# Eight-core transformer block: first loads recut, query stack loaded 16 rows at a time, and a new step order

### Which function is being tuned?

```python
# x (4, 1024, 256); D = 256, 16 heads of 16, hidden 1024; proj1 (1024, 256), proj2 (256, 1024)
def _layernorm(x, axis=-1, eps=1e-05):
    m = jnp.mean(x, axis=axis, keepdims=True)
    v = jnp.var(x, axis=axis, keepdims=True)
    return (x - m) / jnp.sqrt(v + eps)

def _L0_attn_ref(x, Wq_sem, Wk_sem, Wq_geo, Wk_geo, Wv, Wo):
    q_sem, k_sem = _split_heads(x @ Wq_sem.T, H), _split_heads(x @ Wk_sem.T, H)
    q_geo, k_geo = _rope(_split_heads(x @ Wq_geo.T, H)), _rope(_split_heads(x @ Wk_geo.T, H))
    v = _split_heads(x @ Wv.T, H)
    q, k = jnp.concatenate([q_sem, q_geo], -1), jnp.concatenate([k_sem, k_geo], -1)
    scores = jnp.einsum('bhqd,bhkd->bhqk', q, k) * scale
    scores = jnp.where(causal, scores, jnp.finfo(jnp.float32).min)
    attn = jax.nn.softmax(scores, axis=-1)
    out = jnp.einsum('bhqk,bhkd->bhqd', attn, v)
    return out.transpose(0, 2, 1, 3).reshape(B, S, ATTN_DIM) @ Wo.T

def _L0_ffn_ref(x, proj1, proj1_bias, proj2, proj2_bias, gate_w):
    h = jax.nn.gelu(jnp.einsum('lne,he->lnh', x, proj1) + proj1_bias, approximate=False)
    return jnp.einsum('lnh,eh->lne', h, proj2) + proj2_bias

x = x + 0.5 * _L0_ffn_ref(_layernorm(x), ...)
x = x + _L0_attn_ref(_layernorm(x), ...)
x = x + 0.5 * _L0_ffn_ref(_layernorm(x), ...)
```

### Which lines change?

The first weight is loaded in four pieces instead of two, the second in two pieces instead of one, and both come ahead of the tokens of tiles 4 to 7. The bias `b1` is issued by ScalarE's queue, and `b2` has its own semaphore and its own step `half_bias`. The loads of the query stack were a transfer for each part of the queries, with the part repeated by a broadcast; they are one transfer per 16 rows, six instead of three. `down 0 0` waits for each half of the second weight by itself. And the order of the steps is new throughout:

```diff
@@ -102,39 +102,41 @@
 NQK = 4
 
 
+W1, W2 = 4, 2
+
+
 
 
 
 
 ORDER_TEXT = """
-    stats 0-1, norm 0-1, weight 0, transpose 0-1, stats 2-3, norm 2-3, weight 1-2, up 0 0-1, base 0, transpose 2,
-    up 0 2, base 1, up 0 3, transpose 3, up 0 4, constants, up 0 5-7, base 2-3, up 1 0, weight 3-5, down 0 0 0-1,
-    down 0 1 0-1, down 0 2 0, stats 4, down 0 2 1, down 0 3 0-1, norm 4, stats 5, up 1 1-2, norm 5, up 1 3,
-    transpose 4, up 1 4-5, transpose 5, up 1 6-7, qkv 0 0, mask_rows, parts 0 0, qkv 0 1-2, parts 0 1,
-    down 1 0 0-1, down 1 1 0-1, qkv 0 3, parts 0 2, stats 6, parts 0 3, down 1 2 0-1, down 1 3 0, load_keys 0 0,
-    down 1 3 1, stats 7, norm 6-7, values 0 0-1, load_queries 0 0, transpose 6-7, load_keys 0 1, maxima 0 0-1,
-    qkv 1 0, load_queries 0 1, parts 1 0, qkv 1 1, values 1 0, qkv 1 2, values 1 1, maxima 0 2-5, parts 1 1,
-    qkv 1 3, split_max 0, max_rows 0, maxima 1 0-2, load_keys 1 0, maxima 1 3, parts 1 2-3, maxima 1 4-5, scores 0,
-    split_max 1, maxima 2 0-2, scores 1, maxima 2 3, own_rows 0, load_keys 1 1, maxima 2 4, sums 0, maxima 2 5,
-    load_queries 1 0, max_rows 1, load_queries 1 1, scores 2, split_max 2, maxima 3 0, scores 3, maxima 3 1-2,
-    sums 1, maxima 3 3-4, sums 2, max_rows 2, scores 4, maxima 3 5, split_max 3, sums 3, maxima 4 0-1, scores 5-6,
-    maxima 4 2, sums 4, maxima 4 3-4, sums 5, maxima 4 5-6, scores 7, max_rows 3, scores 8, maxima 4 7, gather 0,
-    sums 6, maxima 4 8, scores 9, maxima 4 9, sums 7, maxima 4 10-11, scores 10, maxima 4 12, sums 8, scores 11,
-    maxima 4 13, split_max 4, sums 9, maxima 5 0, scores 12, maxima 5 1-2, scores 13, maxima 5 3, sums 10,
-    maxima 5 4, max_rows 4, sums 11, scores 14-15, maxima 5 5-7, sums 12-13, maxima 5 8, sums 14-15, maxima 5 9,
-    scores 16, maxima 5 10-11, scores 17, maxima 5 12-13, scores 18, sums 16, split_max 5, maxima 6 0-1, scores 19,
-    maxima 6 2, sums 17-18, max_rows 5, maxima 6 3, scores 20, maxima 6 4, scores 21, maxima 6 5-6, scores 22,
-    maxima 6 7, sums 19, maxima 6 8, scores 23, sums 20, maxima 6 9, scores 24, maxima 6 10-12, sums 21,
-    maxima 6 13, split_max 6, sums 22-23, scores 25-26, maxima 7 0-2, sums 24-25, scores 27, gather 1, maxima 7 3,
-    gather 2, sums 26, max_rows 6, maxima 7 4, scores 28-29, maxima 7 5-7, sums 27-28, scores 30, maxima 7 8-10,
-    gather 3, scores 31-32, maxima 7 11, sums 29, maxima 7 12, scores 33, maxima 7 13, sums 30-31, scores 34-35,
-    sums 32-33, split_max 7, max_rows 7, scores 36, gather 4, attention 0 0, sums 34, scores 37, sums 35,
-    scores 38, sums 36, scores 39, attention 0 1, sums 37, scores 40-41, gather 5, sums 38-39, project 0,
-    scores 42, project 1, scores 43, sums 40, gather 6, scores 44, sums 41, scores 45, attention 1 0, sums 42,
-    scores 46, sums 43, scores 47, sums 44-45, own_rows 1, sums 46-47, stats 8, norm 8, transpose 8, gather 7,
-    up 2 0, attention 1 1, up 2 1-2, project 2-3, stats 9, up 2 3-5, base 8, norm 9, up 2 6-7, down 2 0 0,
-    transpose 9, down 2 0 1, up 3 0, base 9, up 3 1-6, down 2 1 0, up 3 7, down 2 1 1, down 3 0 0-1, down 3 1 0-1,
-    store 0-1
+    stats 0-1, norm 0-1, weight 0, transpose 0-1, weight 1-4, up 0 0-2, half_bias, weight 5, stats 2, up 0 3-5,
+    norm 2, up 0 6-7, down 0 0 0, base 0, stats 3, transpose 2, down 0 0 1, weight 6, down 0 1 0, weight 7,
+    down 0 1 1, down 0 2 0-1, stats 4, norm 3, weight 8, norm 4, base 1, down 0 3 0, mask_rows, transpose 3,
+    down 0 3 1, stats 5, transpose 4, norm 5, up 1 0-2, base 2, transpose 5, up 1 3-4, qkv 0 0, parts 0 0, constants,
+    qkv 0 1, up 1 5-7, down 1 0 0, qkv 0 2, parts 0 1-2, qkv 0 3, down 1 0 1, down 1 1 0-1, down 1 2 0-1, parts 0 3,
+    down 1 3 0, stats 6, down 1 3 1, base 3, load_keys 0 0, stats 7, load_queries 0 0-1, norm 6, values 0 0, norm 7,
+    values 0 1, transpose 6-7, load_keys 0 1, maxima 0 0-1, qkv 1 0, parts 1 0, maxima 0 2, qkv 1 1, values 1 0,
+    maxima 0 3, qkv 1 2, parts 1 1, maxima 0 4-5, parts 1 2, qkv 1 3, values 1 1, split_max 0, maxima 1 0, max_rows 0,
+    maxima 1 1-2, parts 1 3, maxima 1 3-5, maxima 2 0, scores 0, maxima 2 1-2, scores 1, maxima 2 3, load_keys 1 0,
+    maxima 2 4-5, sums 0, load_queries 1 0, max_rows 1, maxima 3 0, split_max 1, scores 2, maxima 3 1, scores 3,
+    maxima 3 2, load_queries 1 1, maxima 3 3, sums 1-3, maxima 3 4, max_rows 2, maxima 3 5, scores 4, maxima 4 0-1,
+    scores 5, own_rows 0, load_keys 1 1, maxima 4 2-3, scores 6, sums 4, max_rows 3, maxima 4 4, gather 0,
+    split_max 2-3, scores 7, maxima 4 5-6, scores 8, maxima 4 7-8, split_max 4-5, sums 5-7, maxima 4 9, scores 9,
+    maxima 4 10-11, sums 8, maxima 4 12, scores 10, maxima 4 13, scores 11, maxima 5 0-1, scores 12, maxima 5 2,
+    sums 9-11, maxima 5 3, max_rows 4, scores 13, maxima 5 4, scores 14, maxima 5 5-6, scores 15, maxima 5 7, sums 12,
+    split_max 6, sums 13, maxima 5 8-9, scores 16, maxima 5 10, scores 17, maxima 5 11-12, sums 14-15, maxima 5 13,
+    scores 18-19, maxima 6 0-2, own_rows 1, sums 16-18, max_rows 5, maxima 6 3-4, gather 1, scores 20, maxima 6 5,
+    scores 21, maxima 6 6-7, sums 19, maxima 6 8, scores 22-23, maxima 6 9-11, scores 24, maxima 6 12, sums 20-23,
+    maxima 6 13, scores 25, gather 2, maxima 7 0-1, scores 26, maxima 7 2, sums 24, scores 27, maxima 7 3-4,
+    max_rows 6, scores 28, maxima 7 5, scores 29, attention 0 0, maxima 7 6-8, scores 30, sums 25-29, maxima 7 9,
+    split_max 7, gather 3, maxima 7 10, scores 31-32, maxima 7 11-12, scores 33, maxima 7 13, sums 30-31,
+    scores 34-35, sums 32-33, max_rows 7, scores 36-37, sums 34-35, attention 0 1, gather 4, scores 38, sums 36-37,
+    scores 39-40, project 0, scores 41, sums 38-39, gather 5-6, scores 42, project 1, stats 8, scores 43, sums 40-41,
+    scores 44-45, sums 42-43, norm 8, scores 46, transpose 8, scores 47, sums 44-45, base 8, sums 46-47, up 2 0,
+    attention 1 0, up 2 1-5, attention 1 1, up 2 6-7, down 2 0 0, project 2-3, stats 9, down 2 0 1, down 2 1 0,
+    norm 9, transpose 9, gather 7, store 0, down 2 1 1, up 3 0-7, down 3 0 0-1, down 3 1 0, store 1, down 3 1 1,
+    base 9
 """
 
 
@@ -211,7 +213,7 @@
 
         behind_h = sb("behind_h", [P, 2, MT, CH])
         probs = [behind_h[:, n // 2, GH * (n % 2):GH * (n % 2 + 1), QH:CH] for n in range(PROBS_RING)]
-        shapes = [(KT, HID // 2), (KT, HID // 2), (MT, D), (KT, 4 * P), (KT, D), (KT, D)]
+        shapes = [(KT, HID // W1)] * W1 + [(MT // W2, D)] * W2 + [(KT, 4 * P), (KT, D), (KT, D)]
         with ExitStack() as c:
             stage = [sb(f"stage{n}", [P, kt, w], c=c) for n, (kt, w) in enumerate(shapes)]
         k_st = sb("k_st", [P, H, S], BF16)
@@ -241,8 +243,8 @@
 
 
...
@@ -241,8 +243,8 @@
 
 
         x_loaded, w_loaded = sems("x_loaded", TILES // 2), sems("w_loaded", len(shapes))
-        bias_loaded, tables_loaded, rows_loaded, consts, ones_ready, hb2_ready = (
-            sem(n) for n in ("bias_loaded", "tables_loaded", "rows_loaded", "consts", "ones_ready", "hb2_ready"))
+        b1_loaded, hb2_loaded, tables_loaded, rows_loaded, consts, ones_ready, hb2_ready = (
+            sem(n) for n in ("b1_loaded", "hb2_loaded", "tables_loaded", "rows_loaded", "consts", "ones_ready", "hb2_ready"))
         w_hi, w1_lo, w_lo = sem("w_hi"), sem("w1_lo"), sem("w_lo")
         stats_done, mean_ready, ve_ready, rstd_ready, xn_ready, base_ready = (
             sem(n) for n in ("stats_done", "mean_ready", "ve_ready", "rstd_ready", "xn_ready", "base_ready"))
@@ -265,12 +267,11 @@
         out_ready, out_stored = sem("out_ready"), sem("out_stored")
 
 
-        halves = [slice(0, HID // 2), slice(HID // 2, HID)]
-        weights = [(w1t[:, cols], w1[:, :, :, cols]) for cols in halves]
-        weights += [(src, dst[:]) for src, dst in ((w2t, w2), (wqkt, wqk), (wvt, wv), (wot, wo))]
-        W1 = 2
-        W2, WQK, WV, WO = 1, 2, 3, 4
-        biases = [(b1_sb[:], b1), (hb2[:], b2.partition_broadcast(P))]
+        quarters_of = [slice(HID // W1 * n, HID // W1 * (n + 1)) for n in range(W1)]
+        weights = [(w1t[:, cols], w1[:, :, :, cols]) for cols in quarters_of]
+        weights += [(w2t[HID // W2 * n:HID // W2 * (n + 1)], w2[:, :, MT // W2 * n:MT // W2 * (n + 1)]) for n in range(W2)]
+        weights += [(src, dst[:]) for src, dst in ((wqkt, wqk), (wvt, wv), (wot, wo))]
+        WQK, WV, WO = W2 + 1, W2 + 2, W2 + 3
         tables = [(cos_sb[:], cos), (sin_sb[:], sin)]
 
 
@@ -366,9 +367,8 @@
                     rows = slice(row, row + DH * len(qp))
                     row += DH * len(qp)
                     src = q_parts_d[t, qp[0]].rearrange("(r h) q -> r h q", h=H)[:, GH * g0:GH * g1]
-                    if len(qp) > 1:
-                        src = src.unsqueeze(0).broadcast_to([len(qp), DH, GH * (g1 - g0), QH])
-                    sp.dma_start(q_st[rows, t, GH * g0:GH * g1, :], src).then_inc(queries_loaded[t][n], 16)
+                    for r in range(rows.start, rows.stop, DH):
```

(42 more changed lines are left out.)

### What did one profiled run look like?

The page is one execution under the profiler, slowest core; times in us unless marked ns, Lnnn a source line. Parts: engine busy times, 40 slices in busy tenths (PEclk is TensorE's granted clock), DMA queues, the critical chain, the costliest instruction groups (busy, mean ns, idle before and its releaser), DMA issues.

```text
span 212.7 us, 3857 instructions; the slowest of 8 cores (206.7 to 212.7 us)
## 1 busy us (share of the span) xinstructions
PE 170.7 (80%) x1512; PEld 129.7 (61%) x1512; DVE 125.6 (59%) x236; ACT 98.3 (46%) x172; POOL 56.1 (26%) x103
## 2 busy tenths in 40 slices
PE   0376699999999915968921989999999994399994
PEld 0263569988899804844500555665655753399993
DVE  2627594356767522688930589889788062557420
ACT  2311879029742210242700445575669884345820
POOL 1213799955023300233130101010103504013000
PEclk9999999999999995896985699999999999979999
DMA  4979500005822559132993201100210111000011
GB/s 142 165 186 314 205 0 3 0 2 59 40 74 74 150 105 159 58 141 59 239 142 69 84 28 37 55 4 0 67 37 29 51 39 50 13 3 0 0 52 49
DMA packets 14830, 15.87 MB, mean 75 GB/s; under 512 B 1580, under 2 KB 13228, under 8 KB 14812
## 3 DMA queue, kind: packets, MB, share of 16 engines
q1 hardware_dynamic: 13996, 15.13, 28.4%
q0 software_dynamic: 816, 0.49, 3.5%
HBM read 12.13 MB, written 3.93 MB: 75 GB/s over the span
## 4 chain that ended last, share of the span: by engine, by line
PE 58%; DMA 18%; DVE 8%; SPq 6%; issue 5%; ACT 3%; POOL 0%; ACTq 0%; DVEq 0%
PE ring L744 22%; PE bank L744 11%; PE pv_ps L909 8%; PE bank L890 7%; DMA stage<-in_w2t 7%; DMA q_st<-n_row 6%; PE ring L862 6%; DMA q_parts_d<-q_parts 3%; DVE h L656 2%; SPq L371 2%; DMA den<-o_d 1%; PE bank L893 1%; SPq L407 1%; DVE nmax L709 1%; DVE res L685 1%
## 5 line engine op out<-in xcount | busy, mean ns | idle before, releaser
L595 ACT ACTIVATE behind_h<-bank 128x1024 f32<-128x1024 f32 (+3 forms) x48 | 37.8, 809 | 23.9 <-PE bank L893 19.9
L744 PE MATMUL ring<-xt,w 128*128 128x512 f32 (+1 forms) x192 | 39.3, 360 | 6.4 <-DVE xt L651 4.3
L711 DVE TENSOR_REDUCE pmax<-ring 128x1 f32<-128x512 f32 (+1 forms) x56 | 35.7, 686 | 5.8 <-PE ring L862 3.5
L744 PEld LDWEIGHTS ring<-xt,w 128*128 128x128 f32 x192 | 30.9, 200 | 12.5 <-ACT g L554 3.4
L862 PE MATMUL ring<-k_st,q_st 104*128 104x512 bf16 (+1 forms) x96 | 30.8, 373 | 7.5 <-issue 6.8
L890 PE MATMUL bank<-q_st,k_st 107*128 107x256 bf16 (+3 forms) x192 | 27.1, 252 | 8.2 <-DMA q_st<-n_row 8.2
L656 DVE TENSOR_TENSOR h<-g,h 128x512 fp32r<-128x512 f32 (+1 forms) x32 | 22.1, 704 | 13.6 <-ACT h L544 13.5
L890 PEld LDWEIGHTS bank<-q_st,k_st 107*128 107x128 bf16 x192 | 17.4, 100 | 16.5 <-DMA q_st<-n_row 8.4
L554 ACT ACTIVATE g<-ring,b_sb 128x512 f32<-128x512 f32 (+1 forms) x32 | 18.4, 580 | 19.2 <-PE ring L744 16.5
L709 DVE TENSOR_REDUCE nmax<-ring 128x1 f32<-128x512 f32 (+1 forms) x24 | 15.0, 683 | 16.5 <-PE ring L866 16.5
L744 PE MATMUL bank<-w,h 128*128 128x256 f32 x192 | 23.4, 280 | 0.0
(11 more groups left out here) (85 smaller groups left out, 218.8 us busy)
## 6 DMA issues: line engine op xcount, KB each, us to landing
k_parts_d<-k_parts SPq DMA_DIRECT2D x4, 384.0 KB, 3.0
k_st<-k_parts_d SPq DMA_DIRECT2D x2, 576.0 KB, 8.8
x<-in_x SPq DMA_DIRECT2D x4, 256.0 KB, 7.7
stage<-in_w1t SPq DMA_DIRECT2D x2, 512.0 KB, 7.7
stage<-in_w2t SPq DMA_DIRECT2D x1, 1024.0 KB, 14.7
o_d<-o_sb SPq DMA_DIRECT2D x8, 128.0 KB, 1.8
q_parts_d<-q_parts SPq DMA_DIRECT2D x4, 192.0 KB, 4.3
k_st<-k_parts_d SPq DMA_DIRECT2D x4, 192.0 KB, 8.3
```

The source lines that it names most:

```text
L595: nc.scalar.activation(probs[u % PROBS_RING][:, :, 0:w], st_ps[u % 2][:, :, 0:w], ACT.Exp, scale=SCALE).then_inc(exp_done, 1)
L711: nc.vector.tensor_reduce(pmax[:, grp, hs, i - 2, piece], src, axis=AX.X, op=ALU.max).then_inc(max_done, 1)
L744: done = nc.tensor.matmul(out, w(pw), acts(pa), start=first and n == 0, stop=last and n == len(PASSES) - 1)
```

### How fast was the old version?

| | before |
|---|---|
| time, median of 2 (us) | 223.56 (221.8 to 225.31) |
| the profiled execution's own time (us) | 214.56 |
| its span, slowest core (us) | 212.7 |
| span of the eight cores (us) | 206.7 to 212.7 |
| PE busy | 170.7 us (80%) |
| DVE busy | 125.6 us (59%) |
| ACT busy | 98.3 us (46%) |
| POOL busy | 56.1 us (26%) |
| PE in the chain that ended last | 58% |
| DMA in that chain | 18% |

### What happened to the run time?

Change in run time: -10.6%.

The changed kernel takes 191.43 us (median of 11 runs, 190.79 to 192.04), the kernel before 223.35 us (median of 10, 212.88 to 226.8). In most of its runs the kernel before had one die at a lower granted clock, and such runs are left out of every comparison here and in the experiments: the ratio is 0.894, with a 95% interval of 0.889 to 0.899, which is about 23 us of 214.

A forecast was written before the change was run, and what follows sets the result against it. The prediction took TensorE to bound the kernel, busy 170.7 of 212.7 us. Gains summed to 17 us, less 2 for new waits; 15 of 212.7 is 7%, so 223.6 us become about 208, range 199 to 217.

The forecast's parts named there:

- Start: Up to ScalarE's first GELU: second weight ahead of later tokens, only one half needed, GELU 6 us earlier; gain 5 us.
- First trip: TensorE's 6.82 us idle before the first maxima: query projections ahead of seven half `down` steps; gain 4 us less 1.
- extra issues: Before the first maxima: three more load issues, taken off the gain of 4 us there as a cost of 1 us.
- Second trip and attention: TensorE's 7.54 us wait for a row of maxima: 16-row transfers spread evenly, last key load moves behind; gain 5 us.
- new waits: Waits in the rewritten attention order, for which 2 us were taken off the sum of 17 us.
- Clock: Around the second DRAM trip, where the granted clock was 0.67: it should fall less; gain another 1 us.
- Last trip: Gather from 177 to 186 us: all eight `up 2` steps and a half `down` cover it instead of three; gain 3 us.
- feared slowdown: From 125 to 177 us: batched `sums` and twelve more load issues make TensorE wait, 229 us; slower given 0.04.

### Why the forecast had the right direction and was too small

The main cause of the 23 us is that TensorE, which binds the kernel, waits less at four places where it had stood for a load or for a trip of data through DRAM with few or no other matmuls beside it: its idle time fell from 42.0 to 26.3 us. The same 1512 matmuls were also busy for 7.7 us less, about half of it by the granted clock and the rest mostly by an order within attention in which they stand closer. Built up in steps, the times are: before 213 to 216 us, query loads by rows 207 to 209, first loads and order of the start 201, last keys behind the rows of maxima 200, new end 195, the order within attention 191.

The forecast was 208 us with a range of 199 to 217, a gain of 15 us or 7%. Measured were 10.6% (ratio 0.894, interval 0.889 to 0.899) and 191.4 us, below the range. Step by step:

- **Start, forecast 5 us: 4.1 us.** The forecast was that ScalarE, no longer held by the load of the second weight, computes its first GELU 6 us earlier. The reason held. ScalarE took weight pieces in program order and waited 8.13 us for 1 MB ahead of its first GELU; with the weights in smaller pieces and the first half of the second one enough, the first GELU came at 15.56 us instead of 22.25. Part was given back: the second tokens landed later (their statistics began at 6.95 us instead of 4.79), and the first matmul of the up projection moved from 11.82 to 12.56 us.
- **First trip, forecast 3 us: 6.6 us.** This is the way of the first queries and keys through DRAM, which was to be covered by seven half `down` steps instead of four. The 6.82 us of idle time ahead of the first maxima were expected to shrink, and went altogether. Two parts of the change act on it, and the forecast counted one: with the query loads by rows alone the wait was 3.00 us; with the new order and the broadcast loads put back there was none ahead of the first maxima, but one of 3.11 us for keys soon after, and up to the first scores the trip took 21.9 us by rows alone and 21.8 by the order alone, against 24.6 before and 18.0 in the changed kernel. It takes both (on one core of a kernel with both, 1.71 us were still left). The forecast also took 1 us off for the extra issues, and the trace shows no wait of that kind.
- **Second trip and attention, forecast 5 us less 2 for new waits: 7.8 us, of which 4.3 us are idle time.** This is the way of the row of maxima, 6 KB, through DRAM, for which TensorE had stood 7.54 us. The forecast was that the broadcast query loads leave a few engines to carry the tail, and that 16 rows per transfer spread it. That is right for a part of the wait: the forecast read it from a DMA share of 0.27 between 111 and 125 us, and that stretch reaches 8.6 us beyond the wait. In the wait itself the queue was full for 3.1 us, and only then came a tail of 4.4 us at a share of 0.30. With the loads by rows alone the tail was gone (the queue was full to the end, 185 GB/s) and a wait of 5.21 us was left. Six transfers cut by heads, which keep the copies outermost, took 213.2 us (one run), as before, with 6.10 us of waiting for the row, so the outermost dimension decides and not the number or size of transfers. The Trainium skill, "DMA: Bandwidth & Descriptors", section "Rules for kernel authors", says the same: a leading broadcast of fewer than 16 copies confines the whole transfer to at most that many engines. These runs agree with it: behind the wait the share was 0.18, by estimate 2.9 engines of sixteen, and the loads have 3 and 2 copies. The full queue is the 1.15 MB of keys ahead of the row; moving them behind, all else equal, brought the wait from 5.12 down to 1.45 us. The forecast names this move but puts no price of its own on it. The new order with broadcast loads was worse than before in this place: 12.21 us, for 205.3 us in all. Only together do they leave 0.25 us, and a wait of 4.55 us for the moved keys, one of the new waits that the 2 us were held back for.
- **Clock, forecast 1 us: about 4 us, the term that was mis-sized.** From the first maxima to 125 us the kernel before ran at a mean granted clock of 0.79 to 0.80, a mixture of the levels of 1.2 and 2.4 GHz, and the changed one at 0.91 and 0.98 in the stretches that answer. The sums over all stretches at the lower level, in the kernel before (from 79.4 to 86.2, 96.4 to 99.8, 110.1 to 120.3, 185.2 to 188.6 us and the last 0.2 us) and in the changed one (80.7 to 84.1 and 111.4 to 114.8 us):

```profile
sum 24.00, PE 14.47 PEld 10.29 DVE 7.59 ACT 3.59 POOL 2.07; mean PE 2.89 PEld 2.06 DVE 1.52 ACT 0.72 POOL 0.41
...
sum 6.80, PE 6.51 PEld 4.54 DVE 4.61 ACT 2.19 POOL 2.48; mean PE 3.25 PEld 2.27 DVE 2.31 ACT 1.10 POOL 1.24
```

  The same scores matmuls started 0.14 us apart at the upper level (at 100.0 us) and 0.26 us apart at the lower (at 116.4 us), so about half of the busy time at the lower level is what the clock costs: by this estimate 4.0 of the 7.7 us, half of the difference between 14.5 and 6.5. These are the slowest cores; over all eight the busy time fell from 172.2 to 164.0 us, the part of it at the lower level from 21.2 to 8.0, and the same estimate gives 6.6 us. A pair of traces shows the price directly: the last 148 matmuls were busy for 19.33 us at a granted clock of 0.93 and for 17.88 us at 1.00. The clock came back only in the kernels whose waits had mostly gone: from the first scores to the end of the waits it was 0.80 before, 0.76 with the query loads by rows alone and a wait of 5.21 us left, 0.81 with the broadcast put back and a wait of 12.21 us, and 0.98 with waits of 1.30 and 3.6 us.
- **Closer matmuls, not in the forecast: 2.7 us.** The forecast knew the new order within attention, with `sums` steps in batches, only as a danger. Between the first maxima and the last sums a kernel that differs from the changed one there only by the order within attention had TensorE busy for 80.53 us, the changed one for 77.85 us, both at a granted clock of 0.96. The 384 products of the `sums` steps alone were busy for 23.2 us before, 22.7 us in that kernel and 20.6 us in the changed one.
- **Last trip, forecast 3 us: 4.9 us.** This is the gather of the last results through DRAM, beside which all `up 2` steps were to stand. Right in kind. The new end alone took 4.6 us off: seven microseconds of the up and down projections stand beside the gather where there were three. TensorE's idle time there fell from 5.9 to 2.1 us.
- **The feared slowdown did not come.** The strongest case for a slower kernel was that twelve more load issues and `sums` steps in batches make TensorE wait in the stretch within attention that was full; from 112 to 158 us TensorE is busy without a gap.

The 15.7 us of idle time that went are close to the 15 us forecast, in part by luck: in the four stages 3.2, 5.5, 4.3 and 2.7 us went where 5, 3, 3 and 3 were forecast, so that too much at the start and too little on the first trip cancel. The sum missed most of the 7.7 us of shorter busy time, and so came out a third too small. The level was missed for another reason as well: 7% were taken off 223.6 us, the median of two runs, while the comparisons rest on runs of the kernel before at 213 to 216 us. Of 223.6 us the measured ratio makes 199.9 us, at the very edge of the range.

What stays open: the new cut of the first loads was not run apart from the new order of the start, so the 8 us of the two are not divided; and the batches of `sums` steps, in which most of the closer packing shows, were not tried by themselves.

### What carries over to other kernels?

When a tiny transfer takes 10 us to land, look at the share of DMA engines in use within the wait itself, in short stretches: in this kernel the low share was that of transfers which few engines carry, the full one that of bytes issued ahead, one wait held both in turn, and each needed its own cure. Ask of every wait of the binding engine what other work could stand beside it, and count with the removed microseconds those that the clock gives back in the stretches around them. And when a reordered stretch without idle time gets shorter, compare its busy time at the same granted clock.

### What did the runs show of the hardware?

- The tail of broadcast loads with 3 and 2 copies outermost ran at a DMA share of 0.30 while a row of 6 KB was waited for and 0.18 behind that (65 and 67 GB/s), about three of sixteen engines by estimate. With one transfer per 16 rows the queue stayed full until the row landed (185 GB/s).
- In the new order with broadcast loads a row of 6 KB landed 16.33 us after its issue: 5.7 us of the wait for it passed at a full queue and 6.5 us at a share of 0.34.
- A wait that is made shorter need not bring the clock back: with one of 5.21 us left, the granted clock around it was 0.76, no better than the 0.80 at 7.54 us.
- Two orders of the same matmuls differed by 2.7 us of TensorE's busy time (80.53 and 77.85 us) at the same granted clock of 0.96. The 384 products with the exponentials took 22.7 us of it where their steps alternate with others, and 20.6 us where they stand in batches.
